# A recurrent token tower on eight cores: query product and its sum whole per step, new engine orders, the scorer's weights first

### What is the reference?

```python
h = tok(x)                     # per token: tanh(x @ W1 + b1) @ W2 + b2, softmax over an axis of length 1, x * weight
h = h + attn(layernorm(h))     # 16 steps in sequence, 1024 lanes, below
h = h + ffn(layernorm(h))      # 8 groups: (x @ W1.T + b1) @ W2.T + b2, no function between them

def step(S, kvq):              # S: 32 blocks of 8x8 for each lane
    k_t, v_t, q_t = kvq
    k_norm = k_t / (jnp.linalg.norm(k_t, axis=-1, keepdims=True) + 1e-06)
    retrieved = jnp.einsum('bnij,bnj->bni', S, k_norm)
    delta = v_t - retrieved
    S_new = jnp.tanh(S + jnp.einsum('bni,bnj->bnij', delta, k_norm))
    Sq = jnp.einsum('bnij,bnj->bni', S_new, q_t).reshape(Bn, NB * BLK)
    out = Sq * jax.nn.silu(Sq)
    return (S_new, out)
```

### What was edited?

The query product and its sum are issued once for each step, over both halves (step 15 keeps two halves), and the counts that others wait for follow. The orders of TensorE, ScalarE, VectorE and GpSimd are written anew all along the kernel. The scorer's first weights `tw1` are the first load on ScalarE's queue. The load of W_q waits for the first columns of x instead of W_k. Nine matmuls on the identity at the start (`rehearse`) are joined by 6, 2 and 2 more, whose result is not used. Two tiny subtractions move from VectorE to GpSimd, W_q is prepared later, and the loads of the feed-forward groups 6 and 7 stand ahead of the first stores. The diff, cut to its core:

```diff
-def two(step, half):
-    return HALVES * step + half + 1
...
             load_rows(0)
             load_weights("v", w_v)
-            sp.wait_ge(rows_in["k"], 16)
+            sp.wait_ge(xt_in[0], 16)
             load_weights("q", w_q)
             load_columns(1)
             load_rows(1)
...
+            def shift(b):
+                lo, hi = BATCHES[b]
+                gp.wait_ge(e_ready, part_of(CHUNKS, hi - 1) + 1)
+                tt(shifted[:, lo:hi], energy[:, lo:hi], energy[:, lo:hi], ALU.subtract).then_inc(shifted_ok[b], 1)
+
...
-            def query_product(n, h):
+            def query_product(n, halves):
                 gp.wait_ge(qry_taken, n + 1)
-                gp.wait_ge(state_new[h], n + 1)
+                for h in halves:
+                    gp.wait_ge(state_new[h], n + 1)
                 if n > 0:
-                    gp.wait_ge(read_ready, two(n - 1, h))
-                tt(out_prod[:, h].rearrange("p (n i j) -> p j n i", i=BLK, j=BLK),
-                   state[:, n % 2, h].rearrange("p (j n i) -> p j n i", j=BLK, i=BLK),
-                   qry[:, n % 2, h * HKEY:(h + 1) * HKEY].rearrange("p (j n) -> p j n", j=BLK).unsqueeze(3)
-                   .broadcast_to([P, BLK, HBLOCKS, BLK]), ALU.mult).then_inc(outp_done, 1)
+                    gp.wait_ge(read_ready, n)
+                lo, hi = halves[0], halves[-1] + 1
+                tt(out_prod[:, lo:hi].rearrange("p h (n i j) -> p h j n i", i=BLK, j=BLK),
+                   state[:, n % 2, lo:hi].rearrange("p h (j n i) -> p h j n i", j=BLK, i=BLK),
+                   qry[:, n % 2, lo * HKEY:hi * HKEY].rearrange("p (h j n) -> p h j n", h=hi - lo, j=BLK).unsqueeze(4)
+                   .broadcast_to([P, hi - lo, BLK, HBLOCKS, BLK]), ALU.mult).then_inc(outp_done, 1)
 
...
             unit_keys(1)
             retrieve(1, 0)
-            query_product(0, 0)
             retrieve(1, 1)
+            shift(1)
             weights(1)
             weight_squares(1)
             variances(1)
             gains(1)
-            query_product(0, 1)
+            query_product(0, [0, 1])
             unit_keys(2)
+            gain_squares(1)
             retrieve(2, 0)
-            gain_squares(1)
-            query_product(1, 0)
             retrieve(2, 1)
-            query_product(1, 1)
+            query_product(1, [0, 1])
             retrieve(3, 0)
-            query_product(2, 0)
+            unit_keys(3)
             retrieve(3, 1)
-            unit_keys(3)
-            query_product(2, 1)
+            query_product(2, [0, 1])
+            retrieve(4, 0)
+            unit_keys(4)
+            retrieve(4, 1)
+            query_product(3, [0, 1])
+            inverse_deviations(0)
+            shift(2)
+            retrieve(5, 0)
             exponential(2)
-            retrieve(4, 0)
-            query_product(3, 0)
+            retrieve(5, 1)
+            query_product(4, [0, 1])
+            retrieve(6, 0)
             weights(2)
-            retrieve(4, 1)
             weight_squares(2)
-            query_product(3, 1)
...
-            def rehearse():
-                for i in range(REHEARSALS):
-                    mm(mix_b[:, 0:P], ident[:], ident[:], start=True, stop=True, skip_group_check=True)
+            def rehearse(count):
+                for i in range(count):
+                    mm(del_b[1][:, 3 * P:4 * P], ident[:], ident[:], start=True, stop=True, skip_group_check=True)
...
-            rehearse()
+            rehearse(REHEARSALS)
             turn_weights("k")
             scorer_columns()
             score(0)
+            keys(0)
             energies(0)
-            keys(0)
             keys(1)
-            pe.wait_ge(proj_ready, 1)
-            turn_weights("v")
+            rehearse(6)
+            pe.wait_ge(e_ready, 1)
+            score(1)
             pe.wait_ge(ksq_ready, 1)
             pe.wait_ge(key_ready, 1)
             keys(2)
+            pe.wait_ge(proj_ready, 1)
+            turn_weights("v")
+            energies(1)
+            rehearse(2)
             value(0, 0)
+            rehearse(2)
             pe.wait_ge(ksq_ready, 3)
             pe.wait_ge(key_ready, 3)
-            turn_weights("q")
-            pe.wait_ge(e_ready, 1)
-            score(1)
+            keys(3)
             value(0, 1)
-            pe.wait_ge(proj_ready, 3)
-            keys(3)
-            pe.wait_ge(scorer_ok, 1)
-            query(0)
-            energies(1)
             pe.wait_ge(ksq_ready, 4)
             pe.wait_ge(key_ready, 4)
+            score(2)
+            value(1, 0)
...
             fn = nc.scalar.activation
 
+            act.dma_start(tw1[:], tok_w1).then_inc(tok_in, 16)
             act.dma_start(scorer_rows[:, 0:P], tok_b1.rearrange("p o -> o p")).then_inc(scorer_in, 16)
             act.dma_start(scorer_rows[:, P:2 * P], tok_w2.rearrange("p o -> o p")).then_inc(scorer_in, 16)
             act.dma_start(scorer_rows[:, 2 * P:2 * P + 1], tok_b2).then_inc(scorer_in, 16)
-            act.dma_start(tw1[:], tok_w1).then_inc(tok_in, 16)
             act.wait_ge(ident_ok, 9)
...
                 act.wait_ge(gain_ok[part_of(BATCHES, n)], 1)
                 if n > 1:
-                    act.wait_ge(outp_done, two(n - 2, 1))
+                    act.wait_ge(outp_done, n - 1)
                 fn(qry[:, n % 2], qry_b[:, 0:DIM], ACT.Copy, scale=gain[:, n:n + 1]).then_inc(qry_taken, 1)
 
             def gate(m):
-                act.wait_ge(read_ready, two(m, 1))
+                act.wait_ge(read_ready, m + 1 if m < STEPS - 1 else STEPS + 1)
                 fn(gate_b, read_sum[:, m % 2], ACT.Silu).then_inc(silu_ready, 1)
...
                 dve.wait_ge(state_new[h], n)
                 if n > 1:
-                    dve.wait_ge(outp_done, two(n - 2, h))
+                    dve.wait_ge(outp_done, n - 1)
                 tt(state[:, n % 2, h], state[:, (n - 1) % 2, h], upd[:], ALU.add).then_inc(sum_done[h], 1)
 
-            def read_out(n, h):
-                dve.wait_ge(outp_done, two(n, h))
+            def read_out(n, halves):
+                dve.wait_ge(outp_done, n + 1 + (halves == [1]))
                 if n > 1:
                     dve.wait_ge(gated_ready, n - 1)
-                nc.vector.tensor_reduce(read_sum[:, n % 2, h * P:(h + 1) * P],
-                                        out_prod[:, h].rearrange("p (c j) -> p c j", j=BLK), AX.X,
+                lo, hi = halves[0], halves[-1] + 1
+                nc.vector.tensor_reduce(read_sum[:, n % 2, lo * P:hi * P],
+                                        out_prod[:, lo:hi].rearrange("p h (c j) -> p (h c) j", j=BLK), AX.X,
                                         ALU.add).then_inc(read_ready, 1)
 
             def gated(m):
...
             row_sums("k")
             centre("k")
+            row_sums("v")
+            shift(0)
+            centre("v")
+            sum_reciprocals(0)
             row_stats(0)
+            square_sums(0)
+            row_moments(0)
             row_stats(1)
-            row_moments(0)
+            weights(0)
+            weight_squares(0)
             row_moments(1)
-            shift(0)
-            row_sums("v")
-            sum_reciprocals(0)
-            centre("v")
-            weights(0)
-            square_sums(0)
-            weight_squares(0)
+            row_stats(2)
+            square_sums(1)
             variances(0)
-            row_sums("q")
             std_reciprocals(0)
-            row_stats(2)
-            centre("q")
-            square_sums(1)
             gains(0)
-            square_sums(2)
-            row_stats(3)
+            row_moments(2)
             key_norm(0)
-            row_moments(2)
-            gain_squares(0)
-            key_norm(1)
             norm_reciprocals(0)
             first_unit_key()
+            key_norm(1)
+            row_stats(3)
+            square_sums(2)
+            gain_squares(0)
...
             dve.wait_ge(sum_done[1], 13)
             outer(14, 0)
             update(14, 0)
-            gated(12)
-            residual(12)
             dve.wait_ge(sum_done[0], 14)
             outer(14, 1)
             update(14, 1)
-            read_out(13, 1)
-            add_outputs(4)
-            gated(13)
-            residual(13)
-            read_out(14, 0)
+            gated(12)
+            read_out(13, [0, 1])
+            residual(12)
             dve.wait_ge(sum_done[1], 14)
             outer(15, 0)
+            gated(13)
+            add_outputs(4)
             update(15, 0)
-            read_out(14, 1)
+            residual(13)
             dve.wait_ge(sum_done[0], 15)
             outer(15, 1)
+            read_out(14, [0, 1])
             update(15, 1)
             gated(14)
-            read_out(15, 0)
             add_outputs(5)
             residual(14)
             late_stats(14)
+            read_out(15, [0])
             late_moments(14)
-            read_out(15, 1)
+            read_out(15, [1])
             late_normalise(14)
```

(349 more changed lines are left out.)

537 lines of the change are left out of this document (210 added, 327 removed).

### What did one profiled run look like?

The page is one execution under the profiler, slowest core; times in us unless marked ns, Lnnn a source line. Parts: engine busy times, 40 slices in busy tenths (PEclk is TensorE's granted clock), DMA queues, the critical chain, the costliest instruction groups (busy, mean ns, idle before and its releaser), DMA issues. The chain is left out here.

```text
span 191.7 us, 3205 instructions; the slowest of 8 cores (188.0 to 191.7 us)
## 1 busy us (share of the span) xinstructions
PE 174.6 (91%) x998; PEld 148.6 (78%) x998; DVE 155.3 (81%) x231; ACT 132.3 (69%) x321; POOL 141.8 (74%) x105
## 2 busy tenths in 40 slices
PE   5689799988897997999899999999999999999974
PEld 5567685866686876878689889888989798998753
DVE  2037665986797988979999998989988999999882
ACT  3119785868773867886978758965857597698650
POOL 2000067587499589999999999899999999995620
PEclk9957999999999999999999999999999999999999
DMA  5859999972000082065009301920390010010103
GB/s 114 231 126 287 338 293 374 256 285 86 3 0 0 0 329 115 0 199 239 2 14 356 128 0 51 368 77 3 104 377 14 0 58 2 0 55 3 56 0 109
DMA packets 7318, 24.23 MB, mean 126 GB/s; under 512 B 772, under 2 KB 3462, under 8 KB 5254
## 3 DMA queue, kind: packets, MB, share of 16 engines
q1 hardware_dynamic: 7152, 23.90, 36.4%
q10 hardware_dynamic: 150, 0.13, 0.7%
HBM read 21.93 MB, written 2.10 MB: 125 GB/s over the span
## 5 line engine op out<-in xcount | busy, mean ns | idle before, releaser
L339 POOL TENSOR_TENSOR out_prod<-state,qry 128x1024 f32<-128x1024 f32 x32 | 66.5, 2089 | 3.6 <-DVE read_sum L1429 2.0
L329 POOL TENSOR_TENSOR ret_prod<-state,key 128x1024 f32<-128x1024 f32 x30 | 59.0, 1967 | 11.4 <-ACT state L984 11.2
L572 PE MATMUL fold_b<-w1g,w2g 128*128 128x257 f32 x256 | 63.9, 383 | 1.2 <-ACT wc L1058 1.2
L572 PEld LDWEIGHTS fold_b<-w1g,w2g 128*128 128x128 f32 x256 | 45.7, 191 | 9.0 <-ACT wc L1058 2.5
L1412 DVE SCALAR_TENSOR_TENSOR upd<-del,gain_sq,key 128x1024 f32<-128x1024 f32 x30 | 38.7, 1292 | 9.6 <-issue 7.1
L1429 DVE TENSOR_REDUCE read_sum<-out_prod 128x128 f32<-128x1024 f32 x32 | 38.6, 1211 | 2.3 <-POOL out_prod L339 2.3
L984 ACT ACTIVATE state<-state 128x1024 f32<-128x1024 f32 x32 | 33.7, 1053 | 4.3 <-DVE state L1423 4.0
L1423 DVE TENSOR_TENSOR state<-state,upd 128x1024 f32<-128x1024 f32 x30 | 36.3, 1210 | 0.4
L456 PE MATMUL rec_b<-ident,ret_prod 128*128 128x128 f32 x240 | 31.3, 274 | 0.8 <-POOL ret_prod L329 0.8
L456 PEld LDWEIGHTS rec_b<-ident,ret_prod 128*128 128x128 f32 x240 | 26.9, 141 | 4.2 <-issue 3.4
L321 POOL TENSOR_TENSOR key<-key,nrecip 128x512 f32<-128x512 f32 (+1 forms) x8 | 9.6, 1206 | 22.6 <-DVE nrecip L1398 22.6
(11 more groups left out here) (122 smaller groups left out, 231.2 us busy)
## 6 DMA issues: line engine op xcount, KB each, us to landing
w1g<-ffn_w SPq DMA_DIRECT2D x8, 1028.0 KB, 6.5
w2g<-ffn_w SPq DMA_DIRECT2D x8, 1024.0 KB, 8.8
out<-h SPq DMA_DIRECT2D x7, 256.0 KB, 2.2
xt<-x_cols SPq DMA_DIRECT2D x3, 512.0 KB, 14.2
x<-x_rows SPq DMA_DIRECT2D x3, 512.0 KB, 14.4
xt<-x_cols SPq DMA_DIRECT2D x2, 256.0 KB, 5.3
x<-x_rows SPq DMA_DIRECT2D x2, 256.0 KB, 7.1
wk_rows<-w_k SPq DMA_DIRECT2D x1, 256.0 KB, 3.0
```

The lines of the kernel that those rows point to most:

```text
L329: tt(ret_prod[:, h].rearrange("p (c i) -> p c i", i=BLK), state[:, (n - 1) % 2, h].rearrange("p (c i) -> p c i", i=BLK), key[:, n, h * HKE ...
L339: tt(out_prod[:, h].rearrange("p (n i j) -> p j n i", i=BLK, j=BLK), state[:, n % 2, h].rearrange("p (j n i) -> p j n i", j=BLK, i=BLK), q ...
L572: last = mm(fold_b[:, 0:DIM + 1], w2g[:, g % RING, o, h * P:(h + 1) * P], w1g[:, g % RING, o, :], start=(o == 0), stop=(o == OT - 1), skip ...
```

### What were the times without the change?

| what | value |
|---|---|
| time, three runs | 193.86, 195.01, 215.21 us (the last one disturbed) |
| profiled execution | 193.8 us, span of its slowest core 191.7 us |
| spans of cores 0 to 7 | 191.0, 189.0, 188.7, 190.5, 188.0, 191.7, 188.5, 191.3 us |
| mean granted TensorE clock of cores 0 to 7 | 0.982, 0.991, 0.991, 0.982, 1.000, 0.982, 1.000, 0.982 |
| busy, slowest core | TensorE 174.6 us, VectorE 155.3, GpSimd 141.8, ScalarE 132.3 |
| first retrieval product | starts at 26.6 us |
| first outer product | starts at 22.86 us |

### What did the forecast say?

From about 26 us GpSimd and TensorE were taken to share the limit. Terms of 1 + 1.5 + 1.5 + 1 = 5 us came off 194.4 us; the forecast was 189.6 us, range 186 to 194.5 us.

### Faster or slower?

New time over old: 0.9665, so faster.

The changed kernel took 187.99 us, and the ratio to the kernel before is 0.9665, with a 95% interval of 0.9618 to 0.9711: 3.35% faster, 6.5 us of 194.4 us (a fourth run of the kernel before took 193.72 us). Two of its four runs, 208.11 and 212.72 us, had a mean granted clock of about 0.855 on half or the whole of a die and are left out of the ratio, like the 215.21 us of before.

What follows compares the result with a forecast made beforehand.

Steps and rivals of the forecast that it cites:

- The loop's new orders: Loop: new orders can put folds into TensorE's idle time between 40 and 80 us, 1 us net.
- something is given back: The later load of W_q and 4 us blocks on GpSimd take back some of the new orders' gain; unpriced separately.
- The 4 us blocks on GpSimd: Loop, GpSimd: these blocks take back some of the new orders' gain, within the 1 us net.
- what had been feared: The later load of W_q takes back some of the new orders' gain, within the 1 us net.
- The start: Ahead of the loop: 1.5 us from the scorer's weights first, about 1.5 us from less idle time or clock fall.
- Joining the query products: GpSimd and VectorE: only starts saved, under 0.1 us a step for GpSimd, less for VectorE, 1 us in all.
- The way to the slower side: Loop: denser TensorE is granted a lower clock, time rises to about 200 us; slower by over 2%: 0.10.

Runs made afterwards that it cites:

- the old kernel with its start filled: Kernel before with the scorer's weights first and ten identity matmuls in TensorE's gaps at the start, loop orders unchanged: 192.52 us, ratio 0.9868.

### Why was the prediction right, and which term was too small?

The forecast was 189.6 us with a range of 186 to 194.5 us and 0.54 for faster by over 2% (its sum, 5 us off 194.4, gives 189.4); measured were 187.99 us and a ratio of 0.9665. The direction and the main mechanisms held. Of the sum of 5 us the parts came out unequal.

**The main cause** is that TensorE sets the pace from about 40 us on and lost less of its time before that and up to 80 us. Its idle time between 40 and 80 us fell from 4.3 to 0.0 us on the slowest cores, and the fold matmuls done by 80 us rose from 15.6 to 19.9 us of work. The clock at the start is the smaller part: the two cores of the kernel before that kept a clock of 1.000 took 188.0 and 188.5 us, and all cores of the changed kernel took 184.4 to 186.2. With the old orders and only the start repaired the kernel kept 4.0 us of idle time, had done 16.6 us of fold work by 80 us, and took 0.9868 of the time before; the changed kernel beside it on the same chip took 0.9710, 3.1 us less. With 4.6 us of idle matmuls added to the changed kernel between about 45 and 95 us, cores at full clock ended about 4 us later than those of the changed kernel on another chip, and 3.2 to 3.9 us later than cores of the kernel with halved query products on the same chip. That increase is a direct test of what a TensorE slot is worth there; that the new orders win through these slots is argued from it and from the similar size of the amounts. Which engine's order made room for them (the queries taken early, the later W_q, the retrieval products ahead of the query product) was not tried, nor was work added to GpSimd, which the forecast had named as sharing the limit.

**The loop's new orders, counted as 1 us net.** This is the term that was mis-sized. All new orders together, the start's among them, measured 3.1 us. On two cores of one chip without a delay of their own at the start, the changed kernel led the old orders with the repaired start by 1.2 us at step 1 and ended 3.7 us ahead, so the loop's part is about 2 to 2.5 us. The idle time of about 2 us in each of the two stretches had been read rightly. That something is given back was right too: the way from step 1 to step 2 takes 16.4 us in the new orders and 13.5 in the old. But the next two steps win 6.2 us. The 4 us blocks on GpSimd cost nothing that shows (the kernel with halves took 0.9719, the one with whole products 0.9710). Ahead of the loop a new wait of 1.7 us for the second columns of x, which are now issued later (6.46 instead of 4.09 us), stands at 17 us on the slowest core alone, and that core ended 1.6 to 1.8 us behind three without it. So in that execution it cost about what had been feared; that the later load is its cause was not tried.

**The start, counted as 1.5 us for the scorer's weights and 1.5 us for the clock.** Together they measured 2.5 us in the old kernel with both repaired, 1.4 us of it with the weights first alone, though on another chip. The clock at half from 10 us on, which is 1.2 of 2.4 GHz, had been put down to the wait for the weights. That was too simple: with the wait gone it still fell on four of eight cores after a stretch busy 1.44 of 2 us, while the other four were as little busy and kept it. In the old orders it stayed up on all eight once matmuls stood in that gap too; in the new orders it stayed up over 10 us without them. In the trace before, the cores that kept a clock of 1.000 took 188.0 and 188.5 us; the old kernel with its start filled took 187.3 to 188.7 us on seven cores. The Trainium skill's page TensorE: Matmul & The Clock Gate, section What's actually happening, says that TensorE is throttled by default, that activity releases the throttle, and that the two states are 1.2 and 2.4 GHz. The trace agrees in the levels, 0.50 and 1.00 granted.

**Joining the query products, counted as 1 us in all.** Split into halves again the changed kernel took 0.9719 of the time before, whole 0.9710 on the same chip: 0.2 us, within the noise. The estimate of under 0.1 us a step on GpSimd held (two halves occupy it for 3.89 us, a joined product for 3.85 us). The error was to add it to the sum, and VectorE's with it, while TensorE set the pace.

**The way to the slower side, a lower clock inside the loop at 200 us.** It did not come in the two runs of the changed kernel that its ratio rests on: every core's mean stayed at 0.999 or above. On another chip a granted clock of 0.81 did come in the loop, in the old orders too (102 to 118 us) and in the new ones (36 to 52 us). At most 16 us at 0.81 are 3.0 us of TensorE's time, half of what that way had been priced at, and it is not peculiar to the new orders.

### What carries over to other kernels?

Where one engine is full to the end, look for the gain of a new order in the idle time of that engine in the stretches ahead: here 3.2 to 4.1 us of 4.6 us of added work came through to the end. An instruction joined from two halves saves its start only where the engine that runs it sets the pace. At the start of a kernel, look for every gap of TensorE ahead of the fall of its clock, not only for the longest wait, and look at every core: here one core's 1.7 us wait for a load, absent on the other seven, reached the end whole.

### What did the runs show that was not expected?

**A start at nearly half speed that the granted clock does not show.** When the changed kernel ran on the second chip, core 4 took 187.1 us and core 1 184.5 us, both at a mean clock of 1.000. TensorE's timeline of core 4:

```profile
6.00 1.08 PE L446 MATMUL upd<-ident,wk_rows 128*128 128x128 f32 x4
...
8.37 2.08 PE L472 MATMUL fold_b<-xt,tw 128*128 128x256 f32 x4
```

and of core 1:

```profile
5.98 0.60 PE L446 MATMUL upd<-ident,wk_rows 128*128 128x128 f32 x4
...
7.26 1.13 PE L472 MATMUL fold_b<-xt,tw 128*128 128x256 f32 x4
```

The same four matmuls take 2.08 and 1.13 us. All cores begin slowly in the rehearsals, and some speed up only after the first score. The cores that do so ended about 2 us later than the others: 187.7 and 187.8 us against 184.8 to 185.8 in the kernel with halved query products, 190.4 against 187.3 to 188.7 in the old one with its start filled. One such core among eight is enough to set the metric.

**The new wait can bring the fall back.** In one run of the changed kernel the second columns came later on core 6: TensorE waited 3.2 us for them. Windows of that core:

```profile
16.00:18.00 2.00, 1.03 (x8) 0.84 (x8) 1.85 (x9) 1.98 (x5) 0.00 (x0) 1.00 0.94 306
18.00:20.00 2.00, 0.00 (x0) 0.00 (x0) 1.99 (x5) 0.67 (x2) 0.00 (x0) 0.84 1.04 363
20.00:22.00 2.00, 1.80 (x4) 1.50 (x5) 0.92 (x3) 0.00 (x0) 0.73 (x1) 0.50 1.00 375
22.00:28.00 6.00, 5.20 (x12) 3.26 (x11) 3.16 (x6) 2.46 (x3) 1.48 (x1) 0.50 0.98 331
```

It then ran at half clock up to about 29 us and ended at 191.0 us, some 4 us behind the next slowest core, and the run took 192.77 us, where two others took 188.92 and 188.95. That W_q's place in the queue is the cause was not tried.

**A third level of the clock.** On one chip cores were granted 0.81, between the two levels. Windows of the changed kernel with 4.6 us of matmuls added between 45 and 95 us, core 0:

```profile
42.00:56.00 14.00, 14.00 (x82) 12.67 (x81) 9.35 (x12) 8.94 (x20) 12.40 (x6) 0.81 0.11 47
```
